# Two-layer gated cross-attention with routed experts: spare TensorE products ahead of the routed rows, and a new order at the head of each layer-two unit

## The diff under test

On TensorE only. First, between the routing table and the first slot, it does 15 products of 512 columns of ones into `s_bank[3]`, waits for the padding rows, and does 7 more; nothing reads them. Second, in layer two's body the transposes of the normed rows (`upper_normed`) stand directly behind the scores, ahead of part 1 of tile 0 instead of behind it. Third, part 3 of tile 0 goes ahead of the fourth subtraction, so that this one stands next to the first transposes of probabilities.

```diff
+            def keep_bank_busy(n, bank):
+
+                for _ in range(n):
+                    pe.matmul(bank[:, :], onesb[:, :], bcast(onesb[:, :], 4, 1), start=True, stop=True)
...
             pe.wait_ge(ctx_loaded[1][0], 16)
             pe.matmul(m1[:, 256:512], wk[1][:, :], xcT[0][:, 1, :], start=True, stop=True).then_inc(f["first_keys"], 1)
             pe.wait_ge(routed["table"], 1)
+            keep_bank_busy(15, s_bank[3])
+            pe.wait_ge(routed["padded"], 16 * E0)
+            keep_bank_busy(7, s_bank[3])
             pe.wait_ge(load["moe"], 16 * (2 * E0 + 1))
...
                 upper_scores(u)
                 if u != 0:
+                    upper_normed(u + 1)
                     tokens_parts(u, 0, 1)
                 if u == 1:
                     token_transposes(u - 1)
                 if u != 0:
-                    upper_normed(u + 1)
                     tokens_parts(u, 1, 1)
                 subtract_bank(u + 2, 1)
                 subtract_bank(u + 2, 0)
                 upper_queries_keys(u + 3)
                 subtract_bank(u + 2, 2)
-                tokens_parts(u, 0, 2)
+                tokens_parts(u, 0, 2, 3)
                 subtract_bank(u + 2, 3)
-                tokens_parts(u, 0, 3)
                 if u == 0:
                     upper_normed(u + 1)
                 upper_probs(u + 2, 0)
```

## What the kernel has to compute

```python
# layer 1: cross-attention (16 heads of 8), then top-1 of 8 experts
logits = x @ Wr + br; idx = argmax(logits); gate = softmax(logits)[idx]
out = sum_e [idx == e] * gate * (gelu(x @ W1[e] + b1[e]) @ W2[e] + b2[e])
# layer 2: causal cross-attention (16 heads of 8), then a dense mixture of 16 experts
w = softmax(masked relu(norm(x) @ norm(sim) - sigmoid(gates)))
q, k, v = (einsum('ne,neh->nh', w, einsum('nc,ech->neh', x, p)) for p in (q_proj, k_proj, v_proj))
attn = softmax(q @ k.T / sqrt(128)); o = attn @ v
out = einsum('enh,ehc->nc', einsum('ne,nh->enh', w, o), o_proj)
```

## Baseline

| | |
|---|---|
| time, median of 3 | 1778.74 us (1777.32 to 1779.56) |
| profiled execution, its own time | 1782.93 us |
| profiled execution, span | 1781.2 us |
| TensorE matmul busy | 1646.8 us (92%) |
| VectorE busy | 1186.2 us (67%) |
| ScalarE busy | 1082.5 us (61%) |
| GpSimd busy | 1185.6 us (67%) |
| mean granted TensorE clock | 0.963 |
| chain that ended last | TensorE 56%, VectorE 21%, issue 11%, unknown queue 7% |

### Its profile

One profiled execution on the slowest core, in us unless ns is written; L12 is line 12 of the kernel. 1 busy time (PEld: TensorE's weight loads), 2 busy tenths in 40 slices (PEclk: granted clock), 3 DMA queues, 4 the chain that ended last, 5 costly groups with the idle time before them and its releaser, 6 DMA issues.

```text
span 1781.2 us, 50921 instructions
## 1 busy us (share of the span) xinstructions
PE 1646.8 (92%) x15977; PEld 1410.9 (79%) x15978; DVE 1186.2 (67%) x3915; ACT 1082.5 (61%) x2725; POOL 1185.6 (67%) x1715
## 2 busy tenths in 40 slices
PE   6999999996799899999999999999999999999996
PEld 4777676775799678888888888888888888888885
DVE  3555655564355356777777777777778777777785
ACT  3656665663455556666666666666666666666654
POOL 3544444453245557778777878787778787877775
PEclk9989988997899999999999999999999999999998
DMA  2312121222554200000000000000000000000000
GB/s 80 93 53 70 53 66 58 66 70 86 135 146 123 58 19 13 13 20 13 18 15 20 13 18 15 20 13 16 16 19 13 17 16 19 13 16 10 7 7 9
DMA packets 92101, 68.95 MB, mean 39 GB/s; under 512 B 13936, under 2 KB 87696, under 8 KB 91920
## 3 DMA queue, kind: packets, MB, share of 16 engines
q1 hardware_dynamic: 76512, 49.34, 9.6%
q0 software_dynamic: 5120, 12.62, 2.3%
q10 hardware_dynamic: 10288, 4.74, 1.0%
HBM read 35.74 MB, written 22.52 MB: 33 GB/s over the span
## 4 chain that ended last, share of the span: by engine, by line
PE 56%; DVE 21%; issue 11%; another core or an unknown queue 7%; POOL 2%; ACT 1%; DMA 1%; DVEq 1%; SPq 0%; POOLq 0%; ACTq 0%
PE s_bank L1882 7%; PE po L1699 7%; PE s_bank L1883 6%; PE s_bank L1884 6%; PE tb L1684 6%; DVE halves L1461 6%; PE s_bank L1817 4%; PE po L1829 4%; DVE qkv L1450 3%; PE s_bank L1664 2%; PE m L1638 2%; PE s_bank L2032 2%; PE m L1725 2%; DVE mx L1404 1%
## 5 line engine op out<-in xcount | busy, mean ns | idle before, releaser
L726 POOL TENSOR_TENSOR qkv<-qkv,scaled 128x384 f32<-128x384 f32 x480 | 495.7, 1033 | 169.4 <-ACT scaled L1008 139.1
L1008 ACT ACTIVATE scaled<-s_bank,wg 128x384 f32<-128x384 f32 x449 | 257.6, 583 | 129.0 <-PE s_bank L1884 127.5
L1882 PE MATMUL s_bank<-proj_hi,hn_hi 128*128 128x384 f32 x900 | 331.6, 368 | 1.3 <-DVE qkv L1450 1.1
L1450 DVE SCALAR_TENSOR_TENSOR qkv<-s_bank,wg,qkv 128x384 f32<-128x384 f32 x449 | 274.3, 611 | 60.4 <-PE s_bank L1884 48.1
L1883 PE MATMUL s_bank<-proj_lo,hn_hi 128*128 128x384 f32 x900 | 303.8, 338 | 0.0
L1884 PE MATMUL s_bank<-proj_hi,hn_lo 128*128 128x384 f32 x900 | 302.2, 336 | 0.0
L869 ACT ACTIVATE pT<-tb 128x512 f32<-128x512 f32 x256 | 152.6, 596 | 192.5 <-PE tb L1684 125.5
L1882 PEld LDWEIGHTS s_bank<-proj_hi,hn_hi 128*128 128x128 f32 x900 | 169.4, 188 | 17.0 <-ACT scaled L1008 5.9
L1883 PEld LDWEIGHTS s_bank<-proj_lo,hn_hi 128*128 128x128 f32 x900 | 170.1, 189 | 3.0
L1884 PEld LDWEIGHTS s_bank<-proj_hi,hn_lo 128*128 128x128 f32 x900 | 169.3, 188 | 0.0
L1684 PE MATMUL tb<-ident,prob 128*128 128x128 f32 x1024 | 162.9, 283 | 3.7 <-ACT pT L869 3.7
(11 more groups left out here) (290 smaller groups left out, 3855.5 us busy)
## 6 DMA issues: line engine op xcount, KB each, us to landing
xs<-sorted_in SPq DMA_DIRECT2D x71, 128.5 KB, 2.2
kx<-kT SPq DMA_DIRECT2D x256, 32.0 KB
sorted_out<-yo SPq DMA_DIRECT2D x71, 64.0 KB, 1.6
xin<-in_x SPq DMA_DIRECT2D x32, 128.0 KB
cin<-in_ctx SPq DMA_DIRECT2D x32, 128.0 KB
ctx_cols<-xcT SPq DMA_DIRECT2D x32, 128.0 KB
w<-in_L_ffn_W SPq DMA_DIRECT2D x16, 256.0 KB
xcT<-ctx_cols SPq DMA_DIRECT2D x32, 128.0 KB, 2.2
```

Source lines behind the costliest of these rows:

```text
L726: g.tensor_tensor(into, into, scaled[m % SCALED][:, 0:cols], ALU.add).then_inc(dense_added, 1)
L1008: ins = act.activation(into, bank[:, 0:3 * D], ACT.Copy, scale=wg[v % 4][:, 1, k:k + 1])
L1450: v.scalar_tensor_tensor(out=acc, in0=bank[:, 0:3 * D], scalar=wg[w % 4][:, 0, k:k + 1], in1=acc, op0=ALU.mult, op1=ALU.add).then_inc(dens ...
L1882: pe.matmul(bank[:, 0:cols], hi[:, tile], of(proj_hi), start=True, stop=False)
```

## On the chip

Run time stayed within half a per cent, up by 0.17%.

| | before | after |
|---|---|---|
| time, median of 40 | 1779.41 us | 1782.03 us |
| span of the profiled execution | 1781.2 us | 1783.3 us |
| TensorE matmul busy | 1646.8 us | 1645.5 us |
| mean granted TensorE clock | 0.963 | 0.965 |

The ratio is 1.0017, with a 95% interval of 1.0010 to 1.0023: the change costs about 3 us. Single executions of either kernel spread over some 10 us, so the medians carry the verdict. The two profiles, of one execution each, say where the time went.

The account below looks back on a forecast made before the run. TensorE was taken to bound both the start of the slots and the head of each layer-two unit. 1778.7 + 3.2 (spare products) - 1.0 (order) = 1780.9 us, range 1775.5 to 1784.5.

Parts of the forecast that it names:

- The mechanism of the loss: Start of the slots: spare products, in order behind the late context product, delay the first slot's rows; net +3.2 us.
- The size of the delay: Start of the slots: 22 spare products cost 4.6 to 9.2 us and end 5.4 us after the first slot's rows arrive.
- What the clock gives back: Start of the slots: clock rises some 3 us sooner; first transpose to third slot's products takes 4.6 us, not 6.8.
- The sum in the slots: Slots: the spare products' delay less the time given back by the clock, net +3.2 us, kept to the end.
- the slots leave TensorE no slack: Slots: TensorE runs full once started, so the net +3.2 us is kept to the end.
- The order in layer two: Head of layer-two units: one switch of about 0.1 us saved, mostly turned into waiting for maxima; 0.03 us per unit.
- The fourth subtraction: Layer-two units: it moves by one part, half a microsecond, and nobody waits for it yet.
- the term of -1 us for the order: Layer two: 0.03 us saved in each of some 30 units, -1 us in all.
- The strongest way to the other side: Layer-two heads: maxima follow the products behind the scores; 0.2 us per unit, 6 us in all, 1776 us; faster 0.20.

## Afterwards

### Why the prediction was right

Forecast were 1780.9 us, 2.2 us above the first median before of 1778.74, with 3.2 us lost by the spare products and 1.0 us gained by the order. Measured were 1782.03 against 1779.41 us, ratio 1.0017 (1.0010 to 1.0023), or about 3 us slower. The mechanism of the loss came true; the gain did not, and inside the loss two smaller misses cancelled each other.

The main cause of the loss is the place of the 22 spare products. TensorE takes its work in order, and they stand behind a product that waits for the context rows, until 453.4 us before and 454.9 us in the changed kernel. So they leave that wait unfilled and use only the 0.9 us that TensorE then waited for the first slot's rows: they run when these rows are about to land, and hold the slots back. With the spare products as the only change the kernel took 1.0017 times the time before (interval 1.0004 to 1.0029); with the same products moved ahead of that wait it took 0.9990 times (0.9979 to 1.0001).

**The size of the delay.** The forecast took 4.6 to 9.2 us for the products and expected them to delay the first slot by 5.4 us. They took 7.1 us from the first start to the last end, and the first transpose came 5.8 us later behind the start of the context product (7.93 against 2.14).

**What the clock gives back.** The granted clock rose from 0.50 to 1.00 some 8.3 us behind the start of the context product before and 5.4 us behind it with the spares; the forecast had said 3 us sooner. The way from the first transpose to the third slot's products went from 6.84 to 4.61 us, 2.2 us as forecast. The Trainium skill, TensorE: Matmul & The Clock Gate, section "What's actually happening", says that the default state is throttled and that activity releases the throttle; the trace agrees, with a clock of 0.50 while TensorE mostly idled and 1.00 after 5.4 us in which TensorE hardly paused.

**The sum in the slots.** 3.2 us were forecast; from the table's transposes to the last slot product it was 158.44 against 155.26 us, 3.18 more. So close a match is partly luck: a delay of 5.8 us less 2.2 given back leaves 3.6, which is 0.4 above the forecast, and between the third slot and the last another 0.4 us came back (137.06 against 137.42 us), for a reason that was not looked into. With the spare products as the only change the same stage, counted from the context product, took 2.8 us more. That little could come back fits the premise that the slots leave TensorE no slack: it was busy 100 of the 100 us from 480 to 580 in both kernels.

**The order in layer two.** The forecast gave each unit 0.03 us, since the start of the maxima is fixed by something that the trace does not name, and TensorE waits for it. That start stayed 3.0 us behind the scores' start, and a unit took 35.72 against 35.77 us, 0.02 us more saved than forecast. The fourth subtraction came 0.5 us later behind the scores (6.77 against 6.28 us, medians) and the exponential that reads it did not (8.12 against 8.16), so nobody waited for it, as forecast. The unnamed thing is GpSimd's indirect DMA. Two of them run beside the scores, and in nearly every unit of both kernels the maxima start 0.4 to 0.5 us after the second ends. With those rows brought by plain transfers the maxima started 1.3 us behind the scores' start and a unit took 34.0 us, with either order; timed once each, the kernel took 38 us less than the kernel before in the new order and 46 us less in the old.

**What the sum lacked.** In body 1, an early round of layer two's loop, the normed rows are not yet there when the scores end. The transposes, moved ahead of a part and of the token transposes, keep TensorE waiting for 1.60 us instead of 0.43, and that unit took 36.03 us instead of 35.09. This loss of 0.9 us eats most of the 1.1 us that the next 25 units gain. The step that failed is therefore the term of -1 us for the order: it was read from one steady unit, and by the traces the order brings about nothing. With the new order as the only change the time was 1.0000 times that before (0.9987 to 1.0012), which fits but could not by itself tell 0 from -1 us. The measured 3 us are the spares', and the forecast of 2.2 us more was low by about that term. The strongest way to the other side, a gain of 6 us because the maxima follow the products behind the scores, did not come: those products changed and the maxima stayed 3.0 us behind the scores' start.

### What to carry to other kernels

Products that keep the clock up must be put where the engine waits: in an in-order queue that is ahead of the wait, not behind it. Check what the engine's own queue holds in front of them. When a wait's releaser is unnamed, look at what the other engines ran just before it ended, and at units where that work is missing (the last two units before, with no gather beside their scores, had their maxima 1.30 us behind the scores' start, where nearly all the others took 3.0). Work moved forward in a steady loop must also be ready in the first rounds of that loop, where its inputs come later.

### What the runs showed of the hardware

A reduction on VectorE was held up by indirect DMAs on GpSimd. The last two units of the kernel before show it without any experiment. Their maxima, timeline of the unit at 1637.91 us, which no gather accompanies:

```profile
1637.91 1.12 PE L1664 MATMUL s_bank<-kx,qT 32*64 32x256 f32 x32
...
1639.21 1.29 DVE L1404 TENSOR_REDUCE mx<-s_bank 128x8 fp32r<-128x512 f32 x2 [1.28 <-PE s_bank L1664]
```

One unit in the middle tells the same. Its two gathers lie earlier against the scores and 0.97 us apart instead of 0.30:

```profile
1353.18 1.12 POOL L581 DMA_INDIRECT xin<-sorted_out,placei  x1 [0.92 <-POOL shiftb L607]
...
1353.30 1.12 PE L1664 MATMUL s_bank<-kx,qT 32*64 32x256 f32 x32
...
1354.74 2.48 DVE L1404 TENSOR_REDUCE mx<-s_bank 128x8 fp32r<-128x512 f32 x4 [1.31 <-PE s_bank L1664]
...
1355.27 1.03 POOL L581 DMA_INDIRECT xin<-sorted_out,placei  x1 [0.97 <-issue]
```

The maxima start 0.44 us behind the end of the first gather, 1.44 us behind the scores' start, and the unit takes 34.19 us instead of 35.77. So the delay is no fixed time behind the scores: it ends with the gather that is under way.

The Trainium skill, SBUF — State Buffer, section "Who interferes with whom", says of `tensor_reduce` on trn2 that it never contends with GpSimd. Whoever takes from this that such a reduction runs freely beside GpSimd is misled here: this one, from PSUM to a small SBUF tile, starts 1.7 us late beside two indirect DMAs, and the measurement decides. The page speaks of a shared port; that a port is what is held was not shown, only that the wait goes with the indirect DMAs. GpSimd's ordinary additions bring no such wait: in the changed kernel the one at 1214.98, of 1.27 us, is under way when the maxima start at 1215.39.

TensorE's granted clock can fall from 1.00 to 0.50 for 3 to 7 us near 645 us, at the start of layer two, in one execution and not in another. The kernel before had it in its profile, the kernel after had not. Windows of the kernel before, then of the kernel after (0.76 and 0.56 put the fall at 642.6 and the rise at 649.4):

```profile
640.00:645.00 5.00, 3.33 (x46) 1.70 (x45) 3.03 (x9) 1.89 (x5) 1.30 (x4) 0.76 0.05 17
645.00:650.00 5.00, 4.79 (x13) 3.91 (x14) 2.29 (x5) 2.69 (x6) 3.92 (x6) 0.56 0.10 30
```

```profile
645.00:650.00 5.00, 2.96 (x48) 1.55 (x46) 3.80 (x11) 1.89 (x5) 1.30 (x4) 1.00 0.10 26
```

The unit that it falls in takes 31.2 to 31.4 us with the dip (29.9 with a shorter one) and 28.9 without. Of the seven profiles four had it: two with each order, and two without spares, one with them ahead of the context product, one with them behind. So it is no effect that these runs can put down to the change, and the 2.5 us that it seems to give back in the table of stages are chance as far as they show. What decides it was not tried.
